# A decoder's cross-attention layers: transfers one batch earlier, maximum units spread evenly, peak rows sent earlier, unrolled

## The diff under test

For the cross layers alone:

- AHEAD goes from 2 to 3: the projections, the splitting into parts (`hi`, `mid`) and the stack transfers of a batch now come three rounds ahead of its use, in slots 8 to 13 instead of 0 to 5.
- The `max` units, before in slots 14 and 15 and 0 to 5 (two or three a slot), are spread over 16 slots, from slot 4 of one round to slot 3 of the next.
- `parts` goes from slot 6 to 4, `rows` from slot 7 to 6; the first use of the rows, `exp` unit 0 of the next batch, stands at slot 10 as before. `values` goes to slot 7.
- Both cross layers run all rounds straight, without the loop.

The self layer's order stays as it was.

```diff
--- before.py
+++ after.py
@@ -725,7 +725,7 @@
     own_kv = layer == "self"
     w = chip[layer]
     STEPS = BATCHES
-    AHEAD = 2
+    AHEAD = 2 if own_kv else 3
     RING = 4
     score_scale = w["scale"]
 
@@ -741,34 +741,46 @@
 
 
     MAX_EARLY = NMAX // 4
-    ROWS = 4 if own_kv else 6
-    late = list(range(MAX_EARLY, NMAX))
+    ROWS = 4
     PROJ = ("q", "k", "v") if own_kv else ("q", "q_rot", "k", "k_rot")
+    EARLY_PAIRS = 1 if own_kv else 6
     fill = {slot: [] for slot in range(16)}
-    for i in range(ROWS):
-        fill[i] += [("max", 1, u) for u in late[i * len(late) // ROWS:(i + 1) * len(late) // ROWS]]
-    for n, slot in enumerate((0, 1, 4) if own_kv else (0, 1, 2, 3)):
-        fill[slot].append(("proj", 2, n))
-    for n, (hi, mid) in enumerate(((1, 2), (2, 3)) if own_kv else ((2, 3), (4, 5))):
-        fill[hi].append(("hi", 2, n))
-        fill[mid].append(("mid", 2, n))
-    fill[5 if own_kv else 4].append(("norm", 0, 0))
     if own_kv:
+        late = list(range(MAX_EARLY, NMAX))
+        for i in range(ROWS):
+            fill[i] += [("max", 1, u) for u in late[i * len(late) // ROWS:(i + 1) * len(late) // ROWS]]
+        for n, slot in enumerate((0, 1, 4)):
+            fill[slot].append(("proj", 2, n))
+        for n, (hi, mid) in enumerate(((1, 2), (2, 3))):
+            fill[hi].append(("hi", 2, n))
+            fill[mid].append(("mid", 2, n))
+        fill[5].append(("norm", 0, 0))
         fill[14].append(("v_rows", 2, 0))
+        fill[4].append(("parts", 1, 0))
+        fill[5].append(("rows", 1, 0))
+        fill[3].append(("stack", 2, 0))
+        fill[4] += [("v_flat", 2, 0), ("stack", 2, 1)]
+        fill[13].append(("norm", 0, 1))
+        fill[14].append(("oT", 0, 0))
+        for i in (14, 15):
+            fill[i] += [("max", 2, u) for u in range(MAX_EARLY) if u * 2 // MAX_EARLY == i - 14]
+        fill[15].append(("y", 0, 0))
     else:
-        fill[10 if causal else 12].append(("values", 2, 0))
-    fill[ROWS].append(("parts", 1, 0))
-    fill[ROWS + 1].append(("rows", 1, 0))
-    EARLY_PAIRS = 1 if own_kv else 6
-    fill[3].append(("stack", 2, 0))
-    if own_kv:
-        fill[ROWS] += [("v_flat", 2, 0), ("stack", 2, 1)]
-    fill[13].append(("norm", 0, 1))
-    fill[15 if layer == "cross0" else 14].append(("oT", 0, 0))
-    first = 14
-    for i in range(first, 16):
-        fill[i] += [("max", 2, u) for u in range(MAX_EARLY) if u * (16 - first) // MAX_EARLY == i - first]
-    fill[15].append(("y", 0, 0))
+        for u in range(NMAX):
+            slot = 4 + u * 16 // NMAX
+            fill[slot % 16].append(("max", 2 if slot < 16 else 1, u))
+        fill[4] += [("parts", 1, 0), ("norm", 0, 0)]
+        fill[6].append(("rows", 1, 0))
+        for n, slot in enumerate((8, 9, 10, 11)):
+            fill[slot].append(("proj", 3, n))
+        for n, (hi, mid) in enumerate(((10, 11), (12, 13))):
+            fill[hi].append(("hi", 3, n))
+            fill[mid].append(("mid", 3, n))
+        fill[11].append(("stack", 3, 0))
+        fill[7].append(("values", 2, 0))
+        fill[13].append(("norm", 0, 1))
+        fill[15 if layer == "cross0" else 14].append(("oT", 0, 0))
+        fill[15].append(("y", 0, 0))
     order = []
     for slot in range(NEXP):
         u = (slot + NEXP // 4) % NEXP
@@ -796,6 +808,9 @@
                         do(what, n, (None, j + ahead), lambda c, used=used: used + c)
                         used += USES.get(what, 0)
 
+        if not own_kv:
+            straight(range(-AHEAD, STEPS))
+            return
         straight(range(-AHEAD, 0))
         with engine.Fori(0, (STEPS - AHEAD) // TURN) as it:
             first = used
```

## The program it belongs to

```python
q = (layernorm(x) @ Wq.T + bq) -> (b, 16, 256, 8)
k = (ctx @ Wk.T + bk) -> (b, 16, 256, 8)      # v likewise
q = q * cos + rotate_half(q) * sin            # k likewise
scores = einsum('bhqd,bhkd->bhqk', q, k) / sqrt(8)
scores = where(mask, scores, -1e9)            # cross1: causal, -inf
x = x + (softmax(scores) @ v).reshape(b, s, 128) @ Wo.T + bo
```

## The kernel as it stood

| what | value |
|---|---|
| time, median of 3 runs (lowest to highest) | 1888.33 us (1884.43 to 1894.84) |
| the profiled execution's span | 1887.1 us |
| TensorE (PE) busy | 1463.2 us, 78% |
| VectorE (DVE) busy | 812.4 us, 43% |
| ScalarE (ACT) busy | 682.4 us, 36% |
| GpSimd (POOL) busy | 367.2 us, 19% |
| `cross_scores_max` <- `k_stack`, `q_stack`, TensorE | 640 x 252 ns (128 columns) |
| `cross_scores_exp` <- `mask_k`, TensorE | 128 x 438 ns; 44.2 us idle ahead of it, ended by the peak rows' transfer |
| `cross_probs`, ScalarE | 128 x 918 ns |

### One profiled run, no edit

One profiled execution on the slowest core, in us unless ns is written; L12 is line 12 of the kernel. 1 busy time (PEld: TensorE's weight loads), 2 busy tenths in 40 slices (PEclk: granted clock), 3 DMA queues, 4 the chain that ended last, 5 costly groups with the idle time before them and its releaser, 6 DMA issues. The chain is left out here.

```text
span 1887.1 us, 27059 instructions
## 1 busy us (share of the span) xinstructions
PE 1463.2 (78%) x9209; PEld 833.0 (44%) x9209; DVE 812.4 (43%) x2075; ACT 682.4 (36%) x1468; POOL 367.2 (19%) x451
## 2 busy tenths in 40 slices
PE   2699999638788747999757999999996367777465
PEld 1376776414344425666523334333332244454233
DVE  7476765324335256666522122222221243433565
ACT  1266666213333346777511221222212122323121
POOL 0477787111101032111210000000000110100100
PEclk9799999768989978999955566676667577877687
DMA  4200000031321130000012220222200223221000
GB/s 121 19 2 0 0 0 2 23 34 18 30 23 20 16 89 1 1 0 1 0 20 20 21 21 11 21 20 21 22 4 6 39 25 29 27 25 18 1 1 22
DMA packets 81036, 36.44 MB, mean 19 GB/s; under 512 B 30217, under 2 KB 77888, under 8 KB 80832
## 3 DMA queue, kind: packets, MB, share of 16 engines
q1 hardware_dynamic: 80144, 35.06, 14.9%
q10 hardware_dynamic: 816, 0.39, 0.2%
HBM read 12.83 MB, written 1.05 MB: 7 GB/s over the span
## 5 line engine op out<-in xcount | busy, mean ns | idle before, releaser
L1034 ACT ACTIVATE cross_probs<-cross_scores_exp 128x1024 f32<-128x1024 f32 (+1 forms) x128 | 117.3, 918 | 287.3 <-PE cross_scores_exp L1231 148.3
L1094 DVE TENSOR_REDUCE cross_peak<-cross_scores_max 128x2 f32<-128x512 f32 (+1 forms) x224 | 146.0, 685 | 142.9 <-PE cross_scores_max L1198 141.3
L1094 DVE TENSOR_REDUCE self_peak<-self_scores_max 128x2 f32<-128x512 f32 x128 | 88.5, 691 | 234.7 <-PE self_scores_max L1198 234.7
L1198 PE MATMUL self_scores_max<-k_stack,q_stack 96*128 96x256 bf16 x256 | 142.0, 644 | 0.0
L1220 PE MATMUL self_scores_exp<-q_stack,k_stack 128*128 128x256 bf16 x256 | 140.6, 639 | 0.0
L1034 ACT ACTIVATE self_probs<-self_scores_exp 128x1024 f32<-128x1024 f32 x64 | 65.6, 1025 | 199.3 <-PE self_scores_exp L1220 199.3
L1584 DVE TENSOR_TENSOR moe_h_low<-moe_h,moe_h_high 128x512 fp32r<-128x512 f32 x128 | 88.1, 689 | 75.7 <-ACT moe_h_high L1572 75.2
L516 POOL TENSOR_TENSOR seg_swapped<-seg_swapped,table 128x256 f32<-128x256 f32 x128 | 100.0, 781 | 66.5 <-DVE seg_swapped L622 66.5
L564 ACT ACTIVATE seg_probs<-seg_scores,seg_neg_peak 128x80 f32<-128x80 f32 x256 | 80.5, 327 | 81.5 <-DVE seg_neg_peak L625 81.5
L968 POOL TENSOR_TENSOR cross_full<-cross_term 128x256 f32<-128x256 f32 x32 | 23.2, 725 | 397.5 <-DVE cross_term L1089 397.5
L1569 ACT ACTIVATE moe_h<-moe_h,b 128x512 f32<-128x512 f32 x128 | 84.7, 662 | 38.2 <-PE moe_h L1616 33.1
(11 more groups left out here) (379 smaller groups left out, 3068.1 us busy)
## 6 DMA issues: line engine op xcount, KB each, us to landing
q_stack<-cross_part SPq DMA_DIRECT2D x96, 64.0 KB
k_stack<-cross_part SPq DMA_DIRECT2D x96, 64.0 KB
moe_raw<-in_L_ffn_W SPq DMA_DIRECT2D x16, 256.0 KB, 3.1
q_stack<-self_part SPq DMA_DIRECT2D x48, 64.0 KB
k_stack<-self_part SPq DMA_DIRECT2D x48, 64.0 KB
self_yT<-self_oT SPq DMA_DIRECT2D x128, 8.0 KB
seg_w_qkv<-in_L_attn_W_qkv SPq DMA_DIRECT2D x1, 1536.0 KB
self_v_flat<-self_vT SPq DMA_DIRECT2D x8, 128.0 KB
```

The lines of the kernel that those rows point to most:

```text
L1034: act.activation(probs[:, n % RING, 0:cols], p2[n % 2][:, 0:cols], ACT.Exp, scale=score_scale).then_inc(exp_done, 1)
L1094: dve.reduce_max(peak[:, b, qh, h:h + nh], p1[n % 2][:].rearrange("p (h k) -> p h k", h=nh), AX.X)\
L1198: ins = mm(heads[:, i, k0:k0 + wide], lhs, heads_of(k_stack, b, h0 + i, k0, wide)[0:96], start=False, stop=(i == nh - 1 and k0 + wide == k ...
```

## Forecast, written ahead of the run

TensorE was taken to set the pace, stopping once a batch for peaks. Removing 9.5 us a batch, less a new stack wait, left about 4 us in cross0 and 3 in cross1, some 49 us over seven batches each: 1840 us, range 1800 to 1870.

## On the chip

About level: a run takes 0.48% more time than it did.

| | before | after |
|---|---|---|
| time, median of 20 runs each, the same chips (lowest to highest) | 1887.59 us (1882.06 to 1894.84) | 1896.42 us (1886.28 to 1907.83) |
| ratio to before, 95% interval | | 1.0048 (1.0029 to 1.0067): slower by half a per cent |
| span of the profiled execution | 1887.1 us | 1884.8 us |
| TensorE busy | 1463.2 us, 78% | 1425.9 us, 76% |

The profiled execution after (1886.62 us) is near the fastest of its 20 runs. What the two traces show is therefore the mechanism, and not the whole of the 8.8 us between the medians.

A forecast was written before the change was run, and what follows sets the result against it.

The forecast's parts named there:

- the peak waits would go: Both cross layers: TensorE's waits for peak rows and parts removed, 5.9 + 1.3 us a batch, plus about 2.3 us slow clock.
- a new wait on the stack: Both cross layers: transfers take 16 us with issue and landing, so TensorE newly waits 4 to 6 us a batch.
- the ring of three buffers: Stack buffers: batch j+3's transfers start only when batch j's last probabilities are consumed, slot 12, eight slots before first use.
- the rest of the round: Cross rounds outside the 16 us to landing: given no figure of its own, only implied by the forecast savings.
- The forecast savings of 4 and 3 us a batch: Net of removed peak waits and the new stack wait: about 4 us in cross0, 3 us in cross1, over seven batches each.
- slow clock: TensorE after a stop: mask product 0.60 us instead of 0.38; about 2.3 us a batch saved, some returning behind the stack wait.
- TensorE's work as a whole: A batch of cross0: about 24.5 us of its 34.0 us estimated as TensorE work at the fast clock.
- The prediction's round: Cross layers: batch j's last probabilities at slot 12 free the ring, transfers take 16 us, the first maximum unit waits for them.
- The fill-in as neutral: Start of each cross layer: the longer fill-in with the new order claimed about neutral, no figure given.
- unrolling as small: Both cross layers run without the loop: claimed to add little, no figure given.

## Looking back

### Why the prediction was wrong

The prediction was 1840 us in a range of 1800 to 1870; the kernel took 1896.42 us, 0.48% more than before (1.0029 to 1.0067). The main cause: the change replaced one stop of TensorE a batch with another of the same size. Before, TensorE stopped for the peak rows (44.2 us in cross0, 43.8 us in cross1, for eight batches each). After, it stops for the stack transfers (65.2 and 87.9 us, where it had been 22.3 and 23.5 us). With the waits for the peak parts (11.5 and 9.1 us before, none after) the waits for the peaks fell by 103 us in the two layers together, and those for the stack transfers grew by 107 us. In steady rounds TensorE was idle for 7.4 us a batch before and 7.1 after in cross0, and for 7.5 and 10.5 us in cross1. These transfers and TensorE's work form a closed cycle, which takes 33.4 us a batch in cross0 (before: 34.0) and 30.8 us in cross1 (before: 30.3). With a fourth stack buffer and the projections moved ahead of the wait, so that the cycle was opened, the same kernel took 1780.12 us, a ratio of 0.9431 (0.9406 to 0.9456).

**That the peak waits would go: right.** They fell to 1.8 and 3.8 us. The trace shows why they had been long. In the kernel before, a copy of peak rows issued at 1584.53 us was used at 1592.48, 8.0 us later, with the stack transfers holding the DMA engines at 0.65 meanwhile:

```profile
1584.53 0.76 ACTq L1029 DMA_DIRECT2D q_stack<-cross_peak_rows  x1
...
1592.48 0.40 PE L1227 MATMUL cross_scores_exp<-tri_k_mask,ident_b 128*128 128x256 bf16 x1 [6.92 <-DMA q_stack<-cross_peak_rows]
```

After the change, two copies that TensorE waited for, at a DMA share of 0.02 to 0.04, took 2.8 us each:

```profile
1716.37 0.75 ACTq L1044 DMA_DIRECT2D q_stack<-cross_peak_rows  x1
...
1719.20 0.28 PE L1242 MATMUL cross_scores_exp<-tri_k_mask,ident_b 128*128 128x256 bf16 x1 [1.33 <-DMA q_stack<-cross_peak_rows]
```

The two kinds of copy are issued by different engines, ScalarE and SyncE. The Trainium skill, page "DMA: Bandwidth & Descriptors", section "Issuing engines are not separate DMA queues", says that such copies still share the same 16 DMA engines; by that rule, the trace agrees, with 8.0 against 2.8 us.

**That a new wait on the stack would appear: right, but its size failed in cross1.** The prediction set 16 us from the first stack transfer to the landing against 12 us of TensorE's work in cross0 and 10 us in cross1, so waits of 4 and 6 us a batch. Over five steady stops the wait was 24.8 us, 5.0 a batch, in cross0, and 41.6 us, 8.3 a batch, in cross1. The landing took 16.5 to 16.8 us in cross0 and 16.5 to 18.1 us in cross1. The work beside it had been sized too high: TensorE was busy for 10.0 and 11.4 us in two such stretches of cross0, and for 7.71 of 16.90 us in cross1 (1601.22 to 1618.12 us).

**What starts the transfers: named wrongly.** The prediction held that the ring of three buffers sets their start, at slot 12, when the buffer's last `pv` is done. The trace of the kernel after shows two gates close together, and the later one is the last split of the projected keys:

```profile
1598.59 0.70 PE L1183 MATMUL cross_misc<-cross_ctxT,cross_w_k_rot 128*128 128x256 f32 x2 [0.69 <-DVE cross_term L1104]
1599.22 0.42 PE L1268 MATMUL cross_pv<-cross_probs,values 128*32 128x128 f32 x8
...
1600.78 0.41 ACT L1025 ACTIVATE cross_part<-cross_full 128x256 bf16<-128x256 f32 x1
1601.22 0.61 SPq L951 DMA_DIRECT2D q_stack<-cross_part  x1
```

The `pv` that frees the buffer ends at 1599.64 us, the split at 1601.19, and the first transfer is issued at 1601.22. In cross0 the split came 2.4 us after the `pv` (525.77 and 523.36 us). A fourth buffer with nothing else changed left the time at 1893.05 us, 1.0028 of before: the ring alone is not what holds.

**The term of the sum that failed: the rest of the round.** Besides the 16 us to the landing, a round holds the way from the landing to the next transfers. The forecast savings of 4 and 3 us a batch leave for it 14.0 us in cross0 (34.0 less 4 less 16) and 11.3 us in cross1 (30.3 less 3 less 16), slow clock included. Over four rounds it measured 16.7 us on average in cross0 (15.9 to 17.3) and 13.7 us in cross1 (13.3 to 13.9). Part of the excess is work that had been counted beside the transfers and was done behind the landing instead: 0.6 to 2.0 us in cross0, 2.3 us in cross1, by the busy times above. Part is the later gate. Part is the slow clock: after 5.76 us of idle the mask product took 0.61 us at 509.88 and 0.38 us only from 513.10 on. How much each gives was not measured apart. TensorE's work as a whole had been sized about rightly in cross0, at 24.5 us: with the cycle opened and a granted clock of 1.00 it was busy for 23.6 us a round (94.52 us in four). But even there a round took 26.2 us, for short waits in the round, such as those for the projections' bank, that the prediction put at nothing. So the forecast of 4 and 3 us saved a batch became 0.7 us saved and 0.5 us lost.

**What closes the cycle was named only in half.** The prediction's round is itself a circle (landing, TensorE's slots, transfers, landing), but with the ring of buffers as its one link. The other link is TensorE's queue. TensorE takes it in order, and the projections for the next transfers stood behind the wait for the last ones, so they could only be reached once the landing was over. While the transfers run, TensorE soon has nothing left (7.71 us busy of 16.90); while TensorE works, the DMA engines stand at 0.01. Two runs bear this out. With four buffers and the projections four slots earlier, but still behind the wait, cross0 fell to 29.8 us a round and cross1 stayed at 30.7 us (1865.53 us in all). With four buffers and the projections in slots 0 to 3, ahead of the wait, the transfers of cross1 started every 24.0 to 24.2 us. That also moved the splits' start to directly behind the landing. So the order and the buffer of that run are shown to work together; this order with three buffers was not tried. There the ring would still hold the transfers until slot 12, and with three buffers and the projections four slots earlier, where only the ring was left as the gate in that place, the kernel took 1902.94 us, though there the clock also stayed low for longer.

**The fill-in as neutral, unrolling as small: half right.** The unrolled kernel in its old order measured 0.9999 (0.9974 to 1.0025). The fill-in has long stops, 13.1 and 8.9 us ahead of cross0's second and third maximum phases. From the first to the eighth batch's transfers cross0 gained 13.5 us (234.2 to 220.6); but each batch's use now comes later behind its transfers, and from the last ones to the end of the layer it took 6.0 us more (65.7 to 71.7). In cross1 the same two terms are 1.1 us gained and 5.2 us lost. This longer end of each layer, which the prediction put at nothing, is larger than what cross1 lost as a whole in its trace (4.6 us).

**What the loss consists of.** With the change in cross0 alone the kernel took 1880.92 us, a ratio of 0.9974 (0.9957 to 0.9991); in cross1 alone 1893.97 us, 1.0026 (1.0006 to 1.0047). A likely reason for the difference, which no run isolates, is that cross1 has less TensorE work a round to put beside the same transfers. The traces agree in sign. With the new order cross0 took 321.6 us in one trace and 326.2 in another, with the old one 329.2 and 328.1; cross1 took 308.0 and 310.7 us with the new order, 303.4 and 298.0 with the old one (and 292.4 in the fastest run of the unrolled kernel). So the same code differs by several us from one execution to the next, and the 2.3 us by which the profiled execution after is shorter than the one before says little. But the two runs of one layer each add up to about no change, and the gap to the 0.48% of both together is wider than their three intervals allow (about 0.33%, if they are taken as independent). Where the rest arises is open.

### What to carry to other kernels

Before moving a transfer earlier, write down the whole circle: landing, the first instruction that waits for it, everything that stands behind that wait in the same engine's queue and feeds the next transfer, and the next landing. Its length is a floor for the round, however many slots ahead the transfer is named and however many buffers there are. Work that feeds the next transfer belongs ahead of the wait for the last one, and the buffers must be free by then too: here the fourth buffer alone came to +0.3% against the kernel before, the projections moved earlier but still behind the wait to +1.0%, these two together to -1.0%, and the buffer with the projections ahead of the wait to -5.7%.

### What the runs showed of the hardware that had not been expected

Moving work to directly behind a stop can cost more than it saves, if it is work with waits in it. With the projections in slots 4 to 7 and three buffers the granted clock stayed at 0.50 (1.2 GHz) from 1625 to 1634 us, after a stop of 6.62 us, and the kernel took 1902.94 us, ratio 1.0100 (1.0065 to 1.0136): a pair of them took 1.22 us, with waits of up to 1.27 us between, for the bank they share. In the kernel after, with score and `pv` products there, it was back at full speed 4.3 us after the landing (1622.46 us). With no stops left the clock of cross0 read 1.00 over 104.8 us, where it had read 0.88 to 0.90, so part of the gain of opening the cycle is TensorE's clock. The Trainium skill, page "TensorE: Matmul & The Clock Gate", section "HAM oscillation — how this bites in real kernels", tells of a kernel in which every wait for a DMA lets the clock fall, so that each tile starts slow; this case agrees, with 0.61 us for the first mask product of cross0, in the kernel after, behind each of its steady stops (2.81 to 6.09 us).
